# Second FFN's weight splits moved later, and 4-bit bookkeeping moved ahead of the passage into the first FFN

**Trace summary.** The page is one execution under the profiler, slowest core; times in us unless marked ns, Lnnn a source line. Parts: engine busy times, 40 slices in busy tenths (PEclk is TensorE's granted clock), DMA queues, the critical chain, the costliest instruction groups (busy, mean ns, idle before and its releaser), DMA issues.

```text
span 533.0 us, 11316 instructions; the slowest of 8 cores (526.5 to 533.0 us)
## 1 busy us (share of the span) xinstructions
PE 443.1 (83%) x4672; PEld 224.3 (42%) x4672; DVE 411.8 (77%) x752; ACT 279.7 (52%) x360; POOL 124.1 (23%) x168
## 2 busy tenths in 40 slices
PE   3877778878768899999999999998376588989996
PEld 2433323333344444444444444446333355535453
DVE  5538888968799778988898885587699788488655
ACT  2433545654358867776787665344347576521111
POOL 4611222647320000000000000343638671000000
PEclk9988578978968989999999999999767887999999
DMA  8951000004101011101110011494400540000000
GB/s 219 299 128 62 31 2 3 2 3 61 30 0 41 3 41 41 42 2 41 42 42 2 2 62 60 125 262 149 168 16 20 171 160 2 1 1 1 1 21 20
DMA packets 28835, 31.71 MB, mean 59 GB/s; under 512 B 12528, under 2 KB 18288, under 8 KB 28528
## 3 DMA queue, kind: packets, MB, share of 16 engines
q1 hardware_dynamic: 27920, 30.39, 19.9%
q10 hardware_dynamic: 864, 0.59, 0.5%
HBM read 26.63 MB, written 0.52 MB: 51 GB/s over the span
## 4 chain that ended last, share of the span: by engine, by line
PE 45%; DVE 33%; issue 7%; DMA 4%; SPq 3%; ACT 3%; POOL 3%; ACTq 1%; DVEq 0%; POOLq 0%
PE turn L1689 12%; PE score L2229 7%; PE turn L989 5%; DVE nf_compared L1367 5%; DVE a_Mx L765 5%; PE score L1400 4%; PE score L959 2%; DVE nf_am L1273 2%; PE score L973 2%; PE score L2250 2%; DVE dq_unit L1975 2%; DMA a_Qst<-a_msp 2%; PE score L1405 2%; DMA select<-in_own_rows 2%; PE score L945 2%
## 5 line engine op out<-in xcount | busy, mean ns | idle before, releaser
L1377 ACT ACTIVATE nf_compared<-nf_vn,nf_offset 128x1536 f16<-128x1536 f32 x70 | 107.0, 1568 | 1.8 <-DVE ao L824 1.6
L699 ACT ACTIVATE a_PT<-score 128x1024 f32<-128x1024 f32 (+3 forms) x80 | 64.4, 810 | 64.3 <-PE score L973 45.0
L765 DVE TENSOR_REDUCE a_Mx<-score 128x2 f32<-128x256 f32 (+2 forms) x96 | 79.8, 860 | 22.1 <-PE score L945 21.5
L1400 PE MATMUL score<-nf_compared,nf_diag 64*64 64x512 f16 x800 | 73.7, 394 | 12.5 <-DVE nf_compared L1367 8.5
L1367 DVE TENSOR_SCALAR nf_compared<-nf_vn 128x1536 f16<-128x1536 f32 x80 | 76.0, 950 | 0.0
L973 PE MATMUL score<-a_Qst,a_Kst 50*128 50x256 f16 (+5 forms) x256 | 33.1, 303 | 30.9 <-DVE a_Mx L765 20.3
L1405 PE MATMUL score<-nf_compared,nf_diag 64*64 64x256 f16 x800 | 57.4, 274 | 0.0
L1962 POOL TENSOR_TENSOR nf_compared<-nf_compared,arena 128x256 f32<-128x256 f32 (+1 forms) x10 | 8.9, 921 | 191.4 <-DMA nf_compared<-in_w 191.4
L959 PE MATMUL score<-a_Kst,a_Qst 48*128 48x128 f16 (+2 forms) x192 | 35.4, 374 | 14.5 <-DMA a_Qst<-a_qs 9.7
L1400 PEld LDWEIGHTS score<-nf_compared,nf_diag 64*64 64x64 f16 x800 | 24.1, 108 | 49.4 <-issue 25.5
L611 POOL TENSOR_SCALAR_AFFINE_SELECT a_PT<-a_PT 128x256 f32<-128x256 f32 x64 | 30.1, 488 | 49.5 <-ACT a_PT L699 49.1
(11 more groups left out here) (255 smaller groups left out, 1024.4 us busy)
## 6 DMA issues: line engine op xcount, KB each, us to landing
nf_raw<-in_w SPq DMA_DIRECT2D x22, 256.0 KB, 3.8
dq_unit<-in_w SPq DMA_DIRECT2D x5, 1024.0 KB, 12.5
arena<-in_w SPq DMA_DIRECT2D x1, 2816.0 KB, 17.8
w_raw<-in_wqkv SPq DMA_DIRECT2D x4, 512.0 KB, 9.3
xres<-in_w SPq DMA_DIRECT2D x2, 1024.0 KB, 8.9
ao<-in_w SPq DMA_DIRECT2D x2, 1024.0 KB, 7.9
nf_vn<-in_wqkv SPq DMA_DIRECT2D x4, 384.0 KB, 4.8
nf_compared<-in_w SPq DMA_DIRECT2D x3, 512.0 KB, 6.2
```

What stands on the lines that cost most here:

```text
L699: act.activation(PT[hh][:, :, chunk_at[c]:chunk_at[c] + chunk_n[c]], score[pair_of["T", s, hh, c]][:, :, 0:chunk_n[c]], ACT.Exp, scale=sca ...
L765: dve.tensor_reduce(Mx[:, u, :, e, qt], score[pair_of["S", g, hh, t]][:, :, s_at[qt]:s_at[qt] + KEYS * (qt + 1)], AX.X, ALU.max).then_inc( ...
L1377: act.activation(signs[made % len(signs)], unit.vn[i % 2][:, :], ACT.Sign, scale=SIGN_LINES[n][0], bias=self.offset[:, n:n + 1]).then_inc( ...
L1400: prod = pe.matmul(bank[a][64 * j:64 * j + 64, :], self.diag[half, first + part, :], mask[half, j * D:(j + 1) * D], **ends)
```

**Old kernel.**

- median of 3 runs: 534.83 us (533.41 to 536.35)
- profiled execution, its own time: 535.03 us
- span of its slowest core (core 6): 533.0 us
- spans of the eight cores: 526.5 to 533.0 us
- mean granted TensorE clock, core 6: 0.910
- PE busy: 443.1 us, 83%
- DVE busy: 411.8 us, 77%
- ACT busy: 279.7 us, 52%
- POOL busy: 124.1 us, 23%
- chain that ended last, by engine: PE 45%, DVE 33%, issue 7%, DMA 4%

**Task.**

```python
def reference(...):                       # x: [4, 512, 512], float32
    x = x + _L0_attn_ref(_layernorm(x), Wq, Wk, Wv, bq, bk, bv)     # 32 heads of 16, causal
    x = x + _L0_ffn_ref(_layernorm(x), w1, w2, w3)                  # NF4 quantise + dequantise of each weight, then gated FFN, H = 1376
    x = x + _L1_attn_ref(_layernorm(x), Wq, Wk, Wv, Wo)             # 32 query, 8 key heads, rotary, causal
    x = x + _L1_ffn_ref(_layernorm(x), w1, w1_scale, w3, w3_scale, w2, w2_scale)
    return x

def nf4_quant_dequant(w):                 # blocks of 64
    absmax = jnp.max(jnp.abs(flat), axis=1, keepdims=True)
    idx = jnp.searchsorted(bounds, flat / absmax)
    return (NF4_CODE[idx] * absmax).reshape(shape)

def linear_dsv3(x, wq, w_scale):          # per token and block of 128 columns
    xq, xs = act_quant(x)
    wdq = wq.reshape(N//128, 128, K//128, 128) * w_scale[:, None, :, None]
    return (xq * xs) @ wdq.T              # INTER = 1792
```

**Change tried.** Three things are changed. In the passage from the first attention into the first FFN, the bounds of units 0 and 1 and the maxima of unit 2 are taken in the first attention's last round, `scaled12(0)` is done ahead of the last normalisation of that attention, and TensorE's first two steps of unit 1's sum come ahead of its four transposes. GpSimd scales unit 3 of the second FFN's weights at the end of the first FFN, ahead of the last power of `norm2`, and unit 3 is split in the second attention's projections. The other splits are moved later by up to two units; the low half of the second set of queries is made after the first maximum.

```diff
@@ attention: gpsimd, scalar
                 def _(pool):
+                    side.pool(pool, -4)
                     entered(pool)
...
                     stack(act, 0, 1)
+                    side.high_first(act)
                     evac_q(1)
...
-                        side.w.high(act, 10, 0)
+                        side.w.high(act, 8, 0)
                         last_exp(2)
                         out_t(LAST - 1, 1)
                         last_exp(3)
+                        side.w.high(act, 8, 1)
                         evacuate(0)
-                        side.w.high(act, 10, 1)
                         evacuate(1)
...
                         last_exp(7)
-                        side.w.high(act, 11, 0)
+                        side.w.high(act, 9, 0)
                         evacuate(3)
-                        side.w.high(act, 11, 1)
+                        side.w.high(act, 9, 1)
                         out_t(LAST, 1)
+                        side.w.high(act, 10, 0)
                         evacuate(4)
+                        side.w.high(act, 10, 1)
@@ attention: vector
                     for i in range(NKG):
                         values(i)
+                    side.low_first(dve)
                     rotate_q(1)
                     if NKG > 1:
                         low(1, s_kb, s_kd, k32, ks[1])
-                    low(1, s_qb, s_qd, q32[1], qs[1])
+                    if NCH == 3:
+                        low(1, s_qb, s_qd, q32[1], qs[1])
...
                                     maxes(s + 1, hh, t)
+                                if NCH == 2 and (s, n) == (-1, 0):
+                                    low(1, s_qb, s_qd, q32[1], qs[1])
...
-                                if n == AT_BACK + 1 and s >= 1:
+                                if n == AT_BACK + 1 and s >= 1 and not (s == NG and NCH == 3):
                                     norm(s - 1, 1)
...
+                    side.last_norm = lambda: norm(LAST, 1)
                     if TILED:
                         split_max(LAST, 1)
                         norm(LAST - 1, 0)
-                        side.w.low(dve, 10, 0)
+                        side.w.low(dve, 8, 0)
                         norm(LAST - 1, 1)
-                        side.w.low(dve, 10, 1)
+                        side.w.low(dve, 8, 1)
                         norm_tile(0)
+                        side.w.low(dve, 9, 0)
                         side.front.sums(dve, 0)
@@ ffn0: gpsimd, vector, tensor
                     norm2.power(pool, 2)
-                    norm2.power(pool, 3)
...
-                    attended(dve)
...
+                    scaled12(0)
+                    last_norm()
+                    attended(dve)
                     dve.tensor_tensor(xres[...], xres[...], ao0[...], ALU.add).then_inc(s_x1, 1)
...
-                        small = itertools.chain(w12_in.bound(dve, 0) if i == 1 else (), w12_in.bound(dve, i) if new else (),
-                                                w12_in.prepare(dve, i + 1) if i + 1 < HT0 else ())
+                        small = itertools.chain(w12_in.bound(dve, i) if 1 < i < HT0 else (),
+                                                w12_in.prepare(dve, i + 1) if 2 < i + 1 < HT0 else ())
...
-                        if old:
+                        if 1 < i <= HT0:
                             scaled12(i - 1)
...
                         if i == 1:
-                            some(5)
                             norm1.low(dve, 0, NORM_T(0))
                             norm1.low(dve, 1, NORM_T(1))
...
+                        sums(i, range(0, 2))
                         if i == 1:
                             for m in range(QT):
                                 norm1.transpose(pe, m, NORM_T(m))
-                        sums(i, range(0, 2))
...
+                def last_power(pool):
+                    norm2.power(pool, QT - 1)
@@ ffn1: scalar, vector
                     projected(act)
+                    weights.high(act, 11, 0)
+                    weights.high(act, 11, 1)
...
                     projected(dve)
-                    weights.low(dve, 11, 0)
+                    weights.low(dve, 9, 1)
                     input_low(0)
                     front.sums(dve, 1)
                     front.normalise(dve, 1)
-                    weights.low(dve, 11, 1)
+                    weights.low(dve, 10, 0)
+                    weights.low(dve, 10, 1)
                     for n in range(NSTEP + 2):
                         if n < NSTEP:
                             product(n)
                             quantise(n)
                         if n == 0:
                             input_low(1)
+                        if n in (1, 2):
+                            weights.low(dve, 11, n - 1)
                         if 1 <= n <= NSTEP:
                             hidden_low(n - 1)
@@ PrepareNF4.dve (side work of the first attention)
                     for g in ((0, 1), (2,))[h]:
                         self.counted.count(dve, g)
+                if s == NG and h in (0, 2):
+                    for _ in self.w12_in.bound(dve, h // 2):
+                        pass
+                if s == NG and h == 2:
+                    self.prepare(dve, 2)
@@ SplitBlockScaled (side work of the second attention)
-            SCALE = {-2: [3, 4, 5], -1: [6], 0: [7, 8], 1: [9, 10], 2: [11]}
-            SPLIT = {-1: [3], 0: [4, 5], 1: [6, 7], 2: [8, 9], NG - 1: [10, 11]}
+            SCALE = {-4: [3], -2: [4, 5], -1: [6], 0: [7, 8], 1: [9, 10], 2: [11]}
+            SPLIT = {0: [(4, 0), (4, 1)], 1: [(5, 0), (5, 1), (6, 0)], 2: [(6, 1), (7, 0), (7, 1)]}
...
             def pool(self, pool, s):
-                if s == min(self.SCALE):
+                if s == -2:
                     reach(pool, both("a_qd"), 1)
                 for n in self.SCALE.get(s, []):
                     self.w.scale(pool, n)
+                if s == -4:
+                    last_power(pool)
+
+            def high_first(self, act):
+                self.w.high(act, 3, 0)
+                self.w.high(act, 3, 1)
+
+            def low_first(self, dve):
+                self.w.low(dve, 3, 0)
+                self.w.low(dve, 3, 1)
```

More of the change, by code:

```diff
@@ L814, in values @@
                                                          op0=ALU.mult, op1=ALU.add).then_inc(s_v, 1)
+                    tr_base, norm_base = past(s_tr), past(s_norm)
                     def norm(g, u):
-                        reach(dve, s_tr, 2 * g + u + 1)
-                        link = Chain(dve, s_norm, past(s_norm) + 3 * (2 * g + u))
+                        dve.wait_ge(s_tr, tr_base + 2 * g + u + 1)
+                        link = Chain(dve, s_norm, norm_base + 3 * (2 * g + u))
                         t = x_of["back", g, u][:, 0:TQ].rearrange("p (x c) -> p x c", c=32)
@@ L1407, in accumulate, with ffn0 @@
                 prod.then_inc(used, 1)
-        def ffn0(w3_in, w12_in, code, counted, xT1, xq, w1_parts, tables, ahead):
+        def ffn0(w3_in, w12_in, code, counted, xT1, xq, w1_parts, tables, ahead, last_norm):
             am12o, am3o, qscale, qinv, vn = w12_in.am12o, w3_in.am3o, w12_in.qscale, w12_in.qinv, w12_in.vn
@@ L1856, in fed @@
                     e.wait_ge(s_own, OT_)
-                return before_last, fed
+                return before_last, last_power, fed
         class BlockScaledWeights:
@@ L2387, in program @@
             LOAD = {-4: [3, 6, 7, 8], -3: [4, 5], -1: [9], 0: [10], 1: [11]}
-            SCALE = {-2: [3, 4, 5], -1: [6], 0: [7, 8], 1: [9, 10], 2: [11]}
-            SPLIT = {-1: [3], 0: [4, 5], 1: [6, 7], 2: [8, 9], NG - 1: [10, 11]}
+            SCALE = {-4: [3], -2: [4, 5], -1: [6], 0: [7, 8], 1: [9, 10], 2: [11]}
+            SPLIT = {0: [(4, 0), (4, 1)], 1: [(5, 0), (5, 1), (6, 0)], 2: [(6, 1), (7, 0), (7, 1)]}
             def __init__(self, weights, projection, front):
                 self.w, self.projection, self.front = weights, projection, front
-                for table in (self.LOAD, self.SCALE, self.SPLIT):
+                for table in (self.LOAD, self.SCALE):
                     assert sorted(itertools.chain(*table.values())) == list(range(weights.EARLY, weights.NU))
             def split(self, s, at):
-                pieces = [(n, i) for n in self.SPLIT.get(s, []) for i in range(self.w.PIECES)]
-                return [piece for k, piece in enumerate(pieces) if k == at]
+                return self.SPLIT.get(s, [])[at:at + 1] if at >= 0 else []
             def sync(self, sp, s):
@@ L2421, in dve @@
             def dve(self, dve, s, h):
-                for at in ([h - 2] if s >= 0 else range(GH) if h == GH - 1 else []):
-                    for n, i in self.split(s, at):
-                        self.w.low(dve, n, i)
+                for n, i in self.split(s, h - 2):
+                    self.w.low(dve, n, i)
         def prepared(e):
@@ L2462, in program @@
                           nf4, prepared)
```

(4 more changed lines are left out.)

**Forecast.** The chain of waits alternates between VectorE and TensorE; moved VectorE work counts only where VectorE ends last. Terms: -0.5 - 3.5 + 1 + 0.5 + 1 + 1 = -0.5 us, possibly another -0.8, giving 533.5 us (529.5 to 537.5).

**After the run.** Slower: a run takes 1.1% more time than it did.

The changed kernel took 540.21 us (median of 4 runs, 539.68 to 540.79) where the kernel before took 534.98 us beside it: a ratio of 1.0106, 95% interval 1.0084 to 1.0129. By this ratio it is 1.06% slower, some 5.7 us; the two medians stand 5.2 us apart.

What follows compares the result with a forecast made beforehand.

Steps and rivals of the forecast that it cites:

- no change as the likeliest outcome: Whole kernel: chance 0.49 of a time within 0.5%, 0.33 of faster by over 0.5%, 0.18 of slower by over 0.5%.
- Passage into the first FFN: First attention into first FFN: normalisation about 1.5 us later, unit 1 has 4.5 us less to do; gain 0.5 us.
- A stall of VectorE: Passage into the first FFN: transposes follow sum steps waiting for scaled3(0), input's low parts come later, VectorE stalls about 2.5 us.
- GpSimd's scaling of unit 3 beside VectorE: End of the first FFN: the scaling fills a 7.20 us GpSimd gap beside VectorE's critical work; 0.5 us lost.
- The lead-in of the second attention: Before set 0: unit 3's high pieces precede the second query evacuation, that set's low half comes later; 1 us lost.
- Set 0: Second attention, lead-in and set 0: unit 3's low pieces (2.35 us) and a unit 5 piece (1.2) leave; 3.5 us gained.
- Set 3: Second attention: a high piece of 1.05 us precedes the first evacuation, for which the output product waits; 1 us lost.
- Second FFN: Two low pieces of 1.2 us stand ahead of hidden_low, which TensorE's next transposes wait for; 1 us lost.
- Sets 1 and 2: Second attention: three pieces for four may add another 0.8 us of gain.
- The named way to the other side: Unit 3's scaling ends after the last power is wanted and the passage stalls 4 us: 3.5 us more, 537 us.

**Why the prediction was wrong.**

The forecast was 533.5 us (529.5 to 537.5) from a kernel at 534.8, no change as the likeliest outcome. The kernel took 540.21 us, 1.06% more than before (interval 0.84% to 1.29%). A stretch below is the time between the same two instructions in both traces, as the median over the eight cores.

The main cause is two of the moves, unit 3's early scaling and splitting and TensorE's transposes put behind the sum, and each is shown by taking it back alone. With all of unit 3 (GpSimd's scaling and the pieces of ScalarE and VectorE) in its old place the changed kernel ran at 1.0009 of the kernel before; with TensorE's four transposes ahead of the sum again it ran at 1.0029; with both it ran at 0.9934 (0.9902 to 0.9966). So these two cost about 1.0% and 0.8%, they add within intervals of 0.2 to 0.3%, and what is left of the change is a gain of some 0.7%. The step of the forecast that failed by most is the one that took unit 3's low pieces out of set 0 as a gain.

Point by point:

- **Passage into the first FFN, forecast 0.5 us gained; 0.8 us lost.** That the moved bounds, maxima and `scaled12(0)` would put the last normalisation off by about 1.5 us was right: the step from the normalisation before it to this one grew from 3.73 to 5.13 us. A stall of VectorE was also foreseen, of 2.5 us; it was 3.23 us. Two sizes were off. The moved work was booked as a gain of 3.0 us ahead of the stall (4.5 less 1.5) and was worth 2.3: with the transposes first the passage took 50.75 us and in the kernel before 53.02. And the order on TensorE, booked through the stall at 2.5 us, cost 3.1: the passage took 53.83 us with it. TensorE, put behind a sum that waits for `scaled3(0)`, stood idle for 9.69 us and then ran three steps of the sum at 0.64 to 0.67 us each before it came to the transposes. With the transposes first, those ran inside the same wait, and the sums began only 0.64 us later against `scaled3(0)` (1.58 us behind its start and not 0.94). The lower clock was no news of the change, as the kernel before ran up to seven of these steps at 0.64 us. The 0.8 us by itself is within the scatter of the cores of the kernel before (51.96 to 53.87 us); the 3.1 us are not.
- **GpSimd's scaling of unit 3 beside VectorE, forecast 0.5 us; 2.3 us.** The mechanism was named and the term was mis-sized. The 7.20 us gap of GpSimd was real, and the last power did not wait (it was wanted 4.16 us after the scaling ended). But VectorE was on the chain beside it: five low pieces took 4.78 us and not 3.09, one normalisation 1.25 and not 0.55. With the scaling left out both rows fell back, to 3.09 and 0.55 us, and the stretch from the first FFN's last hidden product to its last residual from 23.28 to 20.92 us (20.96 before); the time went to 1.0052 of before. The trace of before had shown the size already, in the same stage: a normalisation of the same form took 1.25 us beside GpSimd's scaling of an earlier unit, and 0.55 us without it.

```profile
351.69 1.25 DVE L291 TENSOR_SCALAR f_xn<-ao,f_n_mv,f_n_rstd 128x512 f32<-128x512 f32 x1 [0.66 <-POOL f_n_rstd L287]
...
357.06 0.55 DVE L291 TENSOR_SCALAR f_xn<-ao,f_n_mv,f_n_rstd 128x512 f32<-128x512 f32 x1 [0.66 <-POOL f_n_rstd L287]
```

- **The lead-in of the second attention, forecast 1 us back; 2.1 us.** The two high pieces of unit 3 took 2.00 us on ScalarE straight ahead of the evacuation of the second queries, and the rotation behind it then stood behind the low pieces, 3.49 us beside GpSimd's scaling of another unit. The first maxima came at 390.9 us, 26.2 us after the last residual, and before at 386.5, 24.2 us after it. With the pieces in their old place and nothing else changed, the stretch from the last residual to the second attention's first exponential fell from 37.66 to 35.31 us (35.59 before).
- **Set 0, forecast 3.5 us gained; 1.3 us.** This step failed in the larger of its terms. The 2.35 us of unit 3's low pieces, at 394.68 us in the trace of before, were taken off in full because the chain of waits ran through them. With the pieces put back there, the stretch up to the first exponential was 35.30 us (35.59 before), and the one behind it, to the split of set 1's first maxima, 10.36 us, the same as without them: they cost nothing there. What leads to the first exponential is ScalarE's evacuation of the third queries, which starts at 394.64 us, before the pieces do, and a table load of 1.28 us:

```profile
394.64 0.39 ACT L640 ACTIVATE a_q<-turn 128x256 f32<-128x256 f32 x1 [6.86 <-PE turn L907]
...
396.64 1.28 ACT L699 ACT_TABLE_LOAD   x1
397.93 0.92 ACT L699 ACTIVATE a_PT<-score 128x896 f32<-128x896 f32 x1
```

In the changed kernel VectorE is idle in the pieces' place, for 0.81 us at 400.32 us and in shorter gaps behind it. The 1.3 us (11.65 to 10.36) are what is left in set 0 once unit 3 is counted out; unit 5's two pieces are what VectorE has less there, though that was not run alone.
- **Set 3, forecast 1 us back; 1.0 us. Second FFN, 1 us back; 0.9 us.** Both held. The first evacuation of the output product waits for a high piece of 1.05 us, and the stretch from the last split of maxima to it grew from 3.04 to 4.02 us; with the evacuation put ahead of the piece it was 3.04 us again. The 0.9 us of the second FFN rest on the two traces alone.
- **Sets 1 and 2, forecast up to 0.8 us gained; nothing seen** (39.60 us before and 39.59 after, in a stretch that scatters by 3 us between cores).

The named way to the other side, a late last power and a stall of 4 us for 537 us in all, was not what happened: the power was not late. The terms as forecast add up to -1.3 us with sets 1 and 2, as measured to +5.8 us. Of the 7.1 us between them set 0 holds 2.2, the scaling 1.8, the passage 1.3, the lead-in 1.1 and sets 1 and 2 0.8, less 0.1 in the second FFN.

A page of the Trainium skill bears on the second point. "SBUF — State Buffer", section "SBUF: two separate sides", states that VectorE and GpSimd share one pair of ports, that whichever comes first holds it for the whole instruction while the other is fully blocked, and that this concerns VectorE instructions in a two-port mode, or with two inputs in SBUF against a GpSimd instruction that reads SBUF. The trace agrees. Low pieces with both inputs in SBUF grew, while those with one input in PSUM stayed at 0.68 and 0.41 us, and a low piece of 128x768 that began 0.01 us before GpSimd's next step kept its 0.94 us, where that step took some 1.8 us. The normalisation grew by 0.7 us; no trace shows whether it ran in a two-port mode. GpSimd took 5.46 us for four steps that took 4.04 us at 377.7 us in the kernel before.

**What to carry to other kernels.**

A gap on one engine is free only if no engine on the chain is slowed by work put in it: before moving GpSimd's work beside VectorE, look in the trace for the same VectorE instruction with and without GpSimd beside it, and count how many such instructions stand in the stretch. In an in-order queue, work that is ready must not stand behind work that waits for something later: four transposes put behind two steps of a sum gave away 3.1 us and with it the 2.3 us that the passage had gained. And a share in the chain of waits is not a price: 2.35 us of pieces on the chain were worth nothing here, as the engine waited in their place once they were gone. The term to book is the step from one instruction of the critical engine to the next, which an edit of that piece alone shows.

**What the runs showed of the hardware.**

GpSimd's elementwise work over four 128x512 blocks, 5.46 us of it, lengthened VectorE's five pieces of 128x512 by 1.69 us and one 128x512 normalisation by 0.70 us; reduced to one column for each block it took 0.80 us and lengthened nothing. Which engine pays went by who began: a piece of 128x768 that VectorE began 0.01 us before GpSimd's step stayed at 0.94 us, and the step took some 1.8 us and not 1.0.

TensorE came out of 9.69 us of idleness at the lower of its two clock levels (1.2 GHz): 0.64 to 0.67 us for a step of 64x512 that took 0.38 to 0.41 us at 2.4 GHz. Where the two groups of eight transposes ran ahead of the same sums without a gap between them, at most two steps on each of the eight cores were slow (on core 4 the first, at 0.59 us). In the kernel before, with 1.05 us of idleness between the two groups, six or seven steps were slow on six of the cores and two on the others. The mean granted clock from 156 to 163 us was 0.82 in the kernel before, 0.80 in the changed one and 1.00 with the transposes first:

```profile
156.00:163.00 7.00, 6.47 (x108) 3.87 (x104) 6.97 (x16) 3.74 (x5) 0.00 (x0) 0.82 0.02 3
```
```profile
156.00:163.00 7.00, 5.25 (x65) 3.84 (x58) 3.73 (x6) 4.66 (x6) 0.00 (x0) 0.80 0.00 0
```
```profile
156.00:163.00 7.00, 6.28 (x120) 3.90 (x116) 6.74 (x10) 5.68 (x6) 0.00 (x0) 1.00 0.01 2
```

These are the windows of the kernel before, of the changed kernel and of the one with the transposes first, each on its slowest core (busy us of PE, PE's loads, DVE, ACT and POOL with their instructions, then PE's clock, the share of the transfers and GB/s). In these 7 us TensorE issued 108, 65 and 120 matmul instructions.
